# Expert layer of a metaformer block: the bias folded into the expert weights, the top-2 choice made for two batches at a time and earlier

**Profile.** How to read it: one execution, slowest core, us unless ns; L and a number is a source line. 1 busy time by engine, 2 the same in 40 slices (tenths; PEclk the granted TensorE clock), 3 DMA queues, 4 the chain that set the end, 5 groups by cost and what they waited for, 6 DMA issues and landing times. The chain is left out here.

```text
span 5378.9 us, 141339 instructions
## 1 busy us (share of the span) xinstructions
PE 5087.3 (95%) x39981; PEld 3897.9 (72%) x39981; DVE 4027.0 (75%) x9968; ACT 3782.6 (70%) x8436; POOL 3396.5 (63%) x6621
## 2 busy tenths in 40 slices
PE   4999999999999999999999999997999999999999
PEld 3777676676766766776766776766888888888887
DVE  4766676666766766666666766767999999999998
ACT  2777677676776776776776777775777777777777
POOL 5555564555555555555555555555888888888888
PEclk9999999999999999999999999998999999999999
DMA  3666666666666666666666666662111111111111
GB/s 78 160 167 157 162 158 157 166 161 157 158 162 158 163 160 160 161 163 158 157 163 150 165 168 154 161 164 74 64 57 61 60 60 63 57 61 63 57 61 59
DMA packets 342696, 678.47 MB, mean 126 GB/s; under 512 B 70111, under 2 KB 109275, under 8 KB 341918
## 3 DMA queue, kind: packets, MB, share of 16 engines
q1 hardware_dynamic: 334118, 667.77, 48.8%
q10 hardware_dynamic: 7800, 2.01, 0.2%
HBM read 172.05 MB, written 108.53 MB: 52 GB/s over the span
## 5 line engine op out<-in xcount | busy, mean ns | idle before, releaser
L685 DVE TENSOR_REDUCE neg_max<-ps_s 128x4 f32<-128x1024 f32 x975 | 1189.2, 1220 | 576.0 <-PE ps_s L385 555.8
L530 ACT ACTIVATE prob<-ps_t 128x1024 f32<-128x1024 f32 x972 | 995.1, 1024 | 506.5 <-PE ps_t L401 484.5
L1280 ACT ACTIVATE scaled<-ps_y,gate 128x128 f32<-128x128 f32 x3072 | 874.8, 375 | 431.5 <-PE ps_y L1222 422.7
L422 PE MATMUL ps_o<-prob,v_sb 128*32 128x256 f32 x7776 | 1027.8, 385 | 15.9 <-ACT prob L530 15.8
L1414 DVE SCALAR_TENSOR_TENSOR part<-ps_y,gate,part 128x128 f32<-128x128 f32 x2304 | 786.3, 341 | 32.0
L401 PE MATMUL ps_t<-st 97*128 97x256 f32 x3888 | 668.3, 294 | 57.3 <-DMA st<-max_rows 56.5
L385 PE MATMUL ps_s<-st 96*128 96x256 f32 x3900 | 666.0, 293 | 46.6 <-issue 25.5
L401 PEld LDWEIGHTS ps_t<-st 97*128 97x128 f32 x3888 | 544.4, 190 | 200.6 <-DMA st<-max_rows 107.0
L422 PE MATMUL ps_r<-prob,ones 128*32 128x256 f32 x5184 | 685.2, 385 | 0.0
L422 PEld LDWEIGHTS ps_o<-prob,v_sb 128*32 128x32 f32 x7776 | 366.8, 109 | 384.5 <-issue 89.9
L667 DVE SCALAR_TENSOR_TENSOR nat<-ps_w,qk_bias,nat 128x512 fp32r<-128x512 f32 x492 | 366.4, 745 | 366.4 <-ACT nat L569 366.4
(11 more groups left out here) (178 smaller groups left out, 12143.9 us busy)
## 6 DMA issues: line engine op xcount, KB each, us to landing
st<-nat SPq DMA_DIRECT2D x1312, 192.0 KB, 4.0
st<-nat SPq DMA_DIRECT2D x1312, 96.0 KB, 3.2
t_in<-mixed SPq DMA_DIRECT2D x101, 512.0 KB, 3.5
out_dram<-t_out SPq DMA_DIRECT2D x192, 256.0 KB, 2.0
y<-in_x_dram SPq DMA_DIRECT2D x152, 256.0 KB, 2.8
acc<-in_x_dram SPq DMA_DIRECT2D x148, 256.0 KB, 3.1
mixed<-acc SPq DMA_DIRECT2D x111, 256.0 KB, 2.7
mixed<-acc SPq DMA_DIRECT2D x185, 128.0 KB, 2.5
```

The costliest lines, as they stand in the source:

```text
L422: mm = pe.matmul(bank[first:first + HD, cols], left, prob[:, h, half * SEQ:(half + 1) * SEQ], start=(half == 0), stop=(half == 1), tile_po ...
L530: act.activation(prob[:, 2 * pair:2 * pair + 2, :].rearrange("p h s -> p (h s)"), ps_t[:], ACT.Exp, scale=SCALE).then_inc(exp_done, 1)
L685: dve.tensor_reduce(neg_max[:, k % 2, 4 * pair:4 * pair + 4], ps_s[:].rearrange("p (a t) -> p a t", a=4), AX.X, ALU.max, negate=True).then ...
L1280: last = act.activation(scaled[:, p, slot % 2, e - ON_DVE, :], ps_y[y][1][:, (e - ON_DVE) * D:(e - ON_DVE + 1) * D], ACT.Copy, scale=gate[ ...
```

**Starting point.**

- time, median of 3 (lowest to highest): 5386.39 us (5383.11 to 5389.84)
- the profiled execution: 5380.67 us, span 5378.9 us
- busy share of the span: PE, DVE, ACT, POOL: 95%, 75%, 70%, 63%
- busy from 4600 to 4700 us, in the expert layer: PE, DVE, ACT, POOL: 98.92, 91.16, 74.16, 80.62 of 100 us
- granted clock in that stretch: 1.00
- second equality test of the choice (L1362, same shape as L1340): 212 ns mean

**Computes.**

```python
# t: tokens of the first part's output, 128 features each
n = (t - mean(t)) / sqrt(var(t) + 1e-5)            # over the 128 features
probs = softmax(n @ router_w + router_b)           # 8 experts
top_p, top_i = top_k(probs, 2)
top_p = top_p / sum(top_p)
expert_out = einsum('bnd,edc->bnec', n, expert_w) + expert_b
out = t + sum over the two chosen k of top_p[k] * expert_out[top_i[k]]
```

**Change tried.**

- The bias no longer has matmuls of its own (two of eight 512-column matmuls of a slot). In the set-up one matmul with ones sums each column of the weights; bias minus that sum, divided by 128, is added to every weight, and the normalised token gets 1 added to each of its features, so that the product holds the bias. The same is done for the router's bias.
- The choice runs for two batches at once (16 tiles, 128 values a partition) in 14 steps, two steps a slot over seven slots of sixteen; the sum of the two products of the logits is taken beforehand, for each batch, by a copy and an addition. Where a constant was added by `tensor_scalar`, a tile of ones is added by `tensor_tensor`.
- The gates of the two experts are put together with one multiplication by the reciprocal at the end.
- The leads grow: transposes from 10 to 22 slots, logits from 7 to 19, statistics from 25 and 24 to 35 and 34, scales from 21 to 33, normalisation from 15..13 to 27..25. The buffers and the lead of the loads stay.

```diff
-def rstd(pool, done, settle, tmp, scale_out, shift_out, minus_half):
+def rstd(pool, done, settle, tmp, scale_out, shift_out, minus_half, more=0.0):
...
-    return pool.tensor_scalar(shift_out, spread, -0.5, 0.0, ALU.mult, ALU.add)
+    return pool.tensor_scalar(shift_out, spread, -0.5, more, ALU.mult, ALU.add)
...
-AUX_JOBS = (("turn0", 10), ("turn1", 10), ("logits", 7))
+CONSTANT = 1.0
+AUX_JOBS = (("turn0", 22), ("turn1", 22), ("logits", 19))
 LEAD = dict(AUX_JOBS)
-CHOOSE_LEAD, CHOOSE_STEPS = 7, 16
-GAP_LEAD = 5
-STATS_LEADS = ((25, (0, 1, 2, 3)), (24, (4, 5, 6, 7)))
-SCALES_LEAD = 21
-NORM_LEADS = ((15, (0, 1, 2)), (14, (3, 4, 5)), (13, (6, 7)))
-BIAS_ROWS = (0, 32, 64)
-FIRST = -25
+CHOOSE_LEAD, CHOOSE_STEPS, STEPS_A_SLOT = 10, 14, 2
+TWO = 2 * TILES
+GAP_LEAD = 6
+STATS_LEADS = ((35, (0, 1, 2, 3)), (34, (4, 5, 6, 7)))
+SCALES_LEAD = 33
+NORM_LEADS = ((27, (0, 1, 2)), (26, (3, 4, 5)), (25, (6, 7)))
+FIRST = -35
 LOADS_AHEAD = 5
-GATE_STEPS = 16
...
-        b_raw = sb("b_raw", [128, E * D])
-        b_rest = sb("b_rest", [128, E * D])
-        b_part = sb("b_part", [128, E * D], F32R)
-        b_rows = sb("b_rows", [128, E * D], F32R)
-        b_one = sb("b_one", [128, TILE], F32R)
+        b_raw = sb("b_raw", [D, E * D])
+        ones = sb("ones2", [D, D])
+        e_sum = sb("e_sum", [D, E * D])
+        r_sum = sb("r_sum", [D, E])
...
-        gate2 = sb("gate2", [TILE, TILES])
-        chosen = sb("chosen", [TILE, TOP, TILES, E])
-        gate = sb("gate", [TILE, RING // 2, TILES, E])
+        logits = sb("logits", [TILE, TWO, E])
+        top = sb("top", [TILE, TOP, TWO])
+        top_no = sb("top_no", [TILE, TOP, TWO])
...
+            @block.tensor
+            def _(pe):
+                pe.wait_ge(set_const, 3)
+                pe.wait_ge(set_in, 16 * 4)
+                flat = e_raw.rearrange("p e w -> p (e w)")
+                for b in range(2):
+                    pe.matmul(ps_y[0][b][:], ones[:], flat[:, b * 512:(b + 1) * 512], start=True, stop=True)
+                pe.matmul(ps_a[0][:, 0:E], ones[:], r_raw[:], start=True, stop=True).then_inc(summed_up, 1)
...
+                dve.wait_ge(summed_up, 1)
+                for b in range(2):
+                    cols = slice(b * 512, (b + 1) * 512)
+                    dve.scalar_tensor_tensor(out=e_sum[:, cols], in0=ps_y[0][b][:], scalar=-CONSTANT, in1=b_raw[:, cols],
+                                             op0=ALU.mult, op1=ALU.add)
+                dve.scalar_tensor_tensor(out=r_sum[:], in0=ps_a[0][:, 0:E], scalar=-CONSTANT, in1=r_bias[:],
+                                         op0=ALU.mult, op1=ALU.add).then_inc(set_step, 1)
+                dve.wait_ge(set_step, 1)
+                e_flat = e_raw.rearrange("p e w -> p (e w)")
+                dve.scalar_tensor_tensor(out=e_flat, in0=e_sum[:], scalar=1.0 / (D * CONSTANT), in1=e_flat,
+                                         op0=ALU.mult, op1=ALU.add)
+                dve.scalar_tensor_tensor(out=r_raw[:], in0=r_sum[:], scalar=1.0 / (D * CONSTANT), in1=r_raw[:],
+                                         op0=ALU.mult, op1=ALU.add).then_inc(set_step, 1)
+                dve.wait_ge(set_step, 2)
                 dve.tensor_copy(e_hi[:], e_raw)
+                dve.tensor_copy(r_parts[:, 0:E], r_raw[:]).then_inc(set_step, 1)
+                dve.wait_ge(set_step, 3)
                 dve.tensor_tensor(e_lo[:], e_raw, e_hi[:].bitcast(F32), ALU.subtract)
                 dve.tensor_tensor(r_parts[:, E:2 * E], r_raw[:], r_parts[:, 0:E].bitcast(F32), ALU.subtract)
...
                     cols = slice(slot % TILES * TILE, (slot % TILES + 1) * TILE)
-                    for b in range(2):
-                        pe.matmul(ps_y[y][b][:], b_one[:], b_rows[:, b * 512:(b + 1) * 512], start=True, stop=False)
                     for tt, ws in ((t_hi, (e_hi, e_lo)), (t_lo, (e_hi,))):
                         for w in ws:
                             for b in range(2):
                                 mm = pe.matmul(ps_y[y][b][:], tt[:, slot // TILES, cols],
                                                w[:, 4 * b:4 * b + 4, :].rearrange("p e c -> p (e c)"),
-                                               start=False, stop=(tt is t_lo))
+                                               start=(w is e_hi and tt is t_hi), stop=(tt is t_lo))
                     mm.then_inc(y_full, 1)
...
-                    act.wait_ge(gap_ready, RING * turn + b + 1)
+                    act.wait_ge(gap_ready, RING // 2 * turn + b // 2 + 1)
                     act.activation(gap[:, 1, :], gap[:, 0, :], ACT.Exp).then_inc(gap_exp, 1)
...
-                    if slot % TILES == 0:
-                        act.wait_ge(gate_step, GATE_STEPS * (RING * turn + slot // TILES + 1))
-                    g = slot // TILES % 3
+                    if slot % TWO == 0:
+                        act.wait_ge(gate_step, CHOOSE_STEPS * (RING // 2 * turn + slot // TWO + 1))
                     for e in range(ON_DVE, E):
                         last = act.activation(scaled[:, p, slot % 2, e - ON_DVE, :],
                                               ps_y[y][1][:, (e - ON_DVE) * D:(e - ON_DVE + 1) * D], ACT.Copy,
-                                              scale=gate[:, g, slot % TILES, e:e + 1])
+                                              scale=gate[:, slot // TWO, slot % TWO, e:e + 1])
                     last.then_inc(act_read[y], 1)
...
+                def logits_of(turn, b):
+                    n = RING * turn + b
+                    bank, jobs = aux(turn, b, "logits")
+                    dve.wait_ge(aux_full[bank], jobs + 1)
+                    if b % 2 == 0:
+                        wait(dve, gate_step, CHOOSE_STEPS * (RING // 2 * turn + b // 2))
+                    products = ps_a[bank][:, 0:TILES * 2 * E].rearrange("p (t a e) -> p t a e", t=TILES, a=2)
+                    mine = logits[:, b % 2 * TILES:(b % 2 + 1) * TILES, :]
+                    dve.tensor_copy(mine, products[:, :, 0, :]).then_inc(logits_half, 1)
+                    dve.wait_ge(logits_half, n + 1)
+                    dve.tensor_tensor(mine, mine, products[:, :, 1, :], ALU.add).then_inc(aux_free[bank], 1)
                 def choose(turn, b, step):
+                    n = RING // 2 * turn + b // 2
                     if step == 0:
+                        for one in (b, b + 1):
+                            bank, jobs = aux(turn, one, "logits")
+                            dve.wait_ge(aux_free[bank], jobs + 1)
+                        ins = dve.tensor_reduce(top[:, 0, :], logits[:], AX.X, ALU.max)
+                    else:
+                        dve.wait_ge(gate_step, CHOOSE_STEPS * n + step)
+                    if step == 1:
+                        ins = dve.tensor_tensor(equal[:], logits[:], wide(top[:, 0, :]), ALU.is_equal)
                     elif step == 2:
+                        ins = dve.tensor_tensor(equal[:], equal[:], number[:], ALU.mult)
                     elif step == 3:
+                        ins = dve.tensor_reduce(top_no[:, 0, :], equal[:], AX.X, ALU.min)
                     elif step == 4:
+                        ins = dve.tensor_tensor(chosen[:, 0, :, :], number[:], wide(top_no[:, 0, :]), ALU.is_equal)
                     elif step == 5:
+                        ins = dve.scalar_tensor_tensor(out=logits[:], in0=chosen[:, 0, :, :], scalar=FAR, in1=logits[:],
+                                                       op0=ALU.mult, op1=ALU.add)
                     elif step == 6:
+                        ins = dve.tensor_reduce(top[:, 1, :], logits[:], AX.X, ALU.max)
                     elif step == 7:
+                        dve.tensor_tensor(gap[:, 0, :], top[:, 1, :], top[:, 0, :], ALU.subtract).then_inc(gap_ready, 1)
+                        ins = dve.tensor_tensor(equal[:], logits[:], wide(top[:, 1, :]), ALU.is_equal)
                     elif step == 8:
+                        ins = dve.tensor_tensor(equal[:], equal[:], number[:], ALU.mult)
                     elif step == 9:
+                        ins = dve.tensor_reduce(top_no[:, 1, :], equal[:], AX.X, ALU.min)
                     elif step == 10:
+                        dve.wait_ge(gap_exp, n + 1)
+                        dve.tensor_tensor(gap[:, 2, :], gap[:, 1, :], ones[:, 0:TWO], ALU.add)
+                        ins = dve.tensor_tensor(chosen[:, 1, :, :], number[:], wide(top_no[:, 1, :]), ALU.is_equal)
                     elif step == 11:
+                        dve.reciprocal(gap[:, 3, :], gap[:, 2, :])
+                        ins = dve.tensor_tensor(chosen[:, 1, :, :], chosen[:, 1, :, :], wide(gap[:, 1, :]), ALU.mult)
                     elif step == 12:
+                        ins = dve.tensor_tensor(chosen[:, 1, :, :], chosen[:, 0, :, :], chosen[:, 1, :, :], ALU.add)
                     elif step == 13:
+                        ins = dve.tensor_tensor(gate[:, b // 2 % (RING // 2), :, :], chosen[:, 1, :, :], wide(gap[:, 3, :]), ALU.mult)
```

(112 more changed lines are left out.)

**Predicted.** VectorE was taken to bound the expert loop at 16.4 us a batch, close to GpSimd's 15.7. Sum: 5386 - 96 (loop) + 8 (longer start) = 5298 us, from 5230 to 5350 in 8 of 10 cases.

**After the run.** New time over old: 0.9849, so faster.

The changed kernel takes 5308.74 us (median of 4, 5303.57 to 5309.9) against 5388.11 us before: the ratio is 0.9849, 95% interval 0.9837 to 0.9861, a gain of about 79 us.

A forecast was written before the change was run, and what follows sets the result against it.

The forecast's parts named there:

- The pace passed from TensorE to VectorE, with GpSimd close behind: Expert layer: without bias matmuls TensorE drops from 17.38 to 13.6 us a batch; VectorE paces at 16.4, GpSimd needs 15.7.
- a forecast of 96: Expert loop: 96 batches, each falling from 17.4 to 16.4 us, take 96 us less in all.
- The 16.4 us: VectorE in the expert loop: estimated time a batch after the change, from 15.9 us busy before.
- The starting point, 17.4: Expert loop before the change: TensorE starts one batch of eight slots every 17.38 us, taken as 17.4.
- the longer start: Before the first slot: longer leads add about one and a half batches of preparation, about 8 us more.
- Part of VectorE's time is waiting for GpSimd: VectorE's choice: stalls behind GpSimd's running instruction, 1.9 us a batch before; fewer such operations, but longer stalls.
- Halving the number of the choice's operations helps: VectorE's choice: half as many stalling operations helps, though they are twice as wide; included in 16.4 us a batch.
- lighter set-up: Set-up before the expert loop: claimed lighter, counted within the about 8 us more for the start, without its own figure.
- The way to end slower, statistics waiting for their load: VectorE's statistics wait behind GpSimd's scales and the load: 2.5 us a batch more, about 5540 us; slower had chance 0.05.

**Why the prediction was right, and which steps missed.**

**The pace passed from TensorE to VectorE, with GpSimd close behind: right, and the main cause of the gain.** The prediction said that TensorE, at 98.92 of 100 us, set 17.4 us a batch, that dropping two of eight matmuls would take it to 13.6, and that VectorE would stop the fall at 16.4, above GpSimd's 15.7. Measured over the whole loop, a batch went from 17.62 to 16.61 us, 97 us in all against the forecast 96. With two matmuls of zeros back in the changed kernel, all else as changed, TensorE was 99.8% busy and the time 5395.18 us, a ratio of 1.0003 to the kernel before: no gain without them. With VectorE's weighings at half width the changed kernel fell to 5241.19 us and stopped at 15.94 us a batch, GpSimd's limit. So of TensorE's 3.8 us a batch only 1.0 came through.

**That 97 us stands beside a forecast of 96 is in part luck.** The 16.4 us were an estimate with no sum behind them: VectorE's busy time, 91% of 17.38 us (15.8; the prediction wrote 15.9), was to rise to 16.4. It fell, from 16.1 us a batch to 15.3 (731.47 and 737.63 us of 800, at 17.62 and 16.61 us a batch). The loop still stands at 16.61 because VectorE is idle for 1.3 us a batch: about 0.5 at the loop's turn, 0.2 for loads, 0.5 in the small gaps between dependent weighings, and none of this was in the 16.4. The starting point, 17.4, left out the turn as well, where the whole loop gives 17.62, and the two errors of 0.2 cancel. The total, forecast 5298 us and measured 5308.74, is off by 10.7 us: 5 are the longer start, and the rest is within the scatter of the attention.

**Part of VectorE's time is waiting for GpSimd: right in kind, with the size off.** The prediction read the first equality test's 800 ns beside its twin's 212 as a wait for GpSimd's running instruction, put such stalls at 1.9 us a batch before, and expected them to grow longer one by one. Over all operations of the choice the excess over the shapes' own time is 1.5 us a batch before (0.59 on the first equality test, 0.35 on the multiplication behind it, 0.33 on the constant added, the rest on two small ones) and 0.96 after. They did not grow one by one: the largest mean excess is 0.59 us before and 0.54 after. One such wait in the changed kernel, VectorE first:

```profile
4624.99 0.88 DVE L1370 TENSOR_TENSOR gap<-gap,ones 128x16 f32<-128x16 f32 x1
```

and GpSimd:

```profile
4624.55 1.29 POOL L1472 TENSOR_TENSOR scaled<-scaled 128x512 f32<-128x512 f32 x1
```

An addition of 16 columns, 165 ns by its shape, lasts until 4625.87, just after GpSimd's addition ends at 4625.84. With GpSimd's first addition halved and nothing changed on VectorE, the excess fell to 0.18 us a batch and the kernel to 5217.79 us. GpSimd costs this loop twice: as the next limit, and inside VectorE's instructions. The Trainium skill, SBUF — State Buffer, section "Who interferes with whom", says that a VectorE instruction with two SBUF inputs contends with a GpSimd instruction that reads SBUF, that the one that comes second waits for the whole of the first, and that `tensor_reduce` never does; the traces agree: the reduction took 276 ns in the changed kernel and with GpSimd lightened. Replacing `tensor_scalar` by adding a tile of ones does not step out of this wait: the addition has two SBUF inputs and took 709 ns on average. The old form took 498 ns in the kernel before, and 175 with only the bias folded, so what it meets on GpSimd counts for more than its form.

**Halving the number of the choice's operations helps: wrong, by what the fold alone gave.** With only the bias folded and the old choice, leads and all, the kernel took 5296.97 us, a ratio of 0.9822 (0.9805 to 0.9838) beside 0.9849 (0.9837 to 0.9861) for the full change. The rewritten choice and the leads brought nothing that the times show; whether they cost a few microseconds is left open, as the intervals touch, though in the profiled executions the expert layer took 1647.8 us with the fold alone and 1656.2 with the full change. The traces say where it went. A weighing starts 0.38 us after the one it depends on, with or without a 64-column operation between, so most steps of the old choice stood in room that was free: nine more such operations a batch, put into the kernel with only the bias folded, left the time at 5298.51 us. A 128-column operation overfills the room, 0.45 us, and nine of them gave 5327.44 us. Not every old step was free: behind the last weighing of a slot the next may start after 0.26 us, and every fourth step stood there and made it 0.39. As an estimate from these rows, steps of two operations left aside, the 16 old steps cost 4 x 0.13 = 0.5 us a batch by their places and the 14 wide ones, for two batches, 7 x 0.07 = 0.5 a batch, so by the places halving their number gains next to nothing. The new choice has fewer stalls (0.96 instead of 1.35 us a batch with the fold alone), but it waits 0.2 us a batch for loads, which the fold alone does not, and its loop is shorter by 0.07 us a batch only, 7 us, less than its start is longer. How the 0.39 us of stalls were used up is worked out from these rows, and not to the end; no run changed the width of the choice alone. The forecast gave VectorE one figure for everything, so this error does not show in its sum.

**The longer start: 8 us forecast, 13.2 measured.** Before the first weighing three batches instead of two are turned, and three instead of one get their logits, one batch after the other. Transposes on TensorE before:

```profile
3668.11 1.97 PE L1195 MATMUL ps_a<-ident,t_norm 128*128 128x128 f32 x8 [45.43 <-ACT t_norm L1256]
...
3674.99 1.97 PE L1195 MATMUL ps_a<-ident,t_norm 128*128 128x128 f32 x8
```

and after:

```profile
3677.79 1.97 PE L1203 MATMUL ps_a<-ident,t_norm 128*128 128x128 f32 x8 [17.57 <-ACT t_norm L1262]
...
3685.34 1.97 PE L1203 MATMUL ps_a<-ident,t_norm 128*128 128x128 f32 x8 [0.57 <-DVE logits L1335]
...
3693.48 1.94 PE L1203 MATMUL ps_a<-ident,t_norm 128*128 128x128 f32 x8 [1.15 <-ACT t_norm L1262]
```

Each batch comes 7 to 8 us after the last one. TensorE's granted clock is 0.50 in this start (1.2 GHz), against 1.00 in the loop: a batch's sixteen logits matmuls take 3.4 us here and 1.7 us in the loop. From the first load to the first weighing it is 25.7 us before and 39.2 after, 13.5 more; the set-up up to that load is 16.0 and 15.7 us, so the "lighter set-up" was worth 0.3 us.

**The way to end slower, statistics waiting for their load: real, but small here.** The prediction priced it at 2.5 us a batch. In the changed kernel VectorE waited 8.7 us in 800 for the load, 0.18 us a batch, and with only the bias folded not at all. With VectorE lightened, so that GpSimd paced, it became 1.46 us a batch, up to 3.6 us at once: the lead of the statistics grew and that of the loads did not, and this wait comes up when GpSimd falls behind.

**Left out of the prediction: the loop's turn.** VectorE stands idle for about 3 us once in every six batches, 43.4 us over the whole loop of the changed kernel. It is told below; it is in the 16.61 us.

**What to carry to other kernels.**

When one engine is relieved, take the next limit from start-to-start distances of its dependent chain, not from its busy share: operations that stand between two dependent ones can be free, so cutting their number brings little, and widening them past the free room costs. Test each part of a composite change alone; here one part gave all of the gain. And count an engine that holds up its neighbour's instructions twice: its own work, and the time it adds inside them.

**What the runs showed of the hardware.**

The gap at the loop's turn. In the changed kernel VectorE stands idle for about 3 us once in every turn of six batches:

```profile
4698.62 1.13 DVE L1404 SCALAR_TENSOR_TENSOR part<-ps_y,gate,part 128x128 f32<-128x128 f32 x3
4702.80 0.35 DVE L1404 SCALAR_TENSOR_TENSOR part<-ps_y,gate,t_in 128x128 f32<-128x128 f32 x1 [3.06 <-issue]
```

One turn earlier the same gap was 2.83 us, at 4604.39. Over the whole loop there are fifteen such gaps, 43.4 us; before the change VectorE had them too (15 in the loop, 43.9 us), but TensorE paced. With only the bias folded they are as long (2.8 to 3.05 us), and the profile puts their end down to TensorE's products. The Trainium skill, Runtime: NRT & Kernel Launch, section "Instruction fetch mechanics", says that a taken branch to a target outside the fetched window stalls for a fetch; a gap with no release behind it at the branch fits that, but no run here removed the branch, so the cause stays open.
